# Block 1's routing labels: eight more columns of each routed row, in place of a table with its own 32 scatters and its own load

## The diff under test

Block 1's table gets rows of 264 numbers instead of 256. Column 256 holds the place, column 257 the share, and the six others are zero. xn becomes a view of a tile with 264 columns, so one indirect DMA sends row, place and share together. The two choices of a token need different labels in the same source row; so POOL first sends all 16 transfers of the first choice, waits, rewrites the labels, and sends the 16 of the second. The table of labels, its clearing, its 32 scatters, its load and the copy of the places go away. Block 1 now has a table of its own, cleared tile by tile by SP during block 0's experts, with two transfers per tile: 128 KB of zeros and 128 pieces of 32 bytes with the padding slots' labels. The ring of slot rows has 8 buffers in both blocks. In block 1 the place and the share are read straight from the ring, so that a buffer is free only when the results of its tile have been returned, and SP waits for that (returned) instead of for PE's transposes (xg_ps) before it loads tile j + 8. Padding slots' places now repeat over 4 tiles.

```diff
-XRING = 6
+XRING = 8
+ROW = 264
+UNUSED = 2 * 2048
...
-            sp.wait_ge(s_zrow, 1)
-            sp.dma_start(slots_dram.rearrange("(n p) d -> p n d", p=P),
-                         zrow[:].unsqueeze(1).to_broadcast([P, SMAX, D])).then_inc(s_zeroed, 16)
-
-            sp.wait_ge(tokens_set, 2)
-            sp.dma_start(labels_dram.rearrange("(j p) c -> p j c", p=P), unused_labels).then_inc(labels_cleared, 16)
+            sp.wait_ge(s_zrow, 3)
+            sp.dma_start(slots_dram[0].rearrange("(n p) d -> p n d", p=P),
+                         zrow[:].unsqueeze(1).to_broadcast([P, SLOTS[0], D])).then_inc(s_zeroed[0], 16)
...
+            def clear_slots(j):
+                rows = slots_dram[1][j * P:(j + 1) * P, :]
+                sp.dma_start(rows[:, 0:D], zrow[:]).then_inc(s_zeroed[1], 16)
+                sp.dma_start(rows[:, D:ROW], unused_labels[:, j % YRING, :]).then_inc(s_zeroed[1], 16)
+
             def expert_rows(L):
                 for j in range(SLOTS[L]):
+                    if L == 0:
+                        clear_slots(j)
                     if j + XRING < SLOTS[L]:
-                        sp.wait_ge(xg_ps, tile(L, j + 1))
+                        if L == 0:
+                            sp.wait_ge(xg_ps, j + 1)
+                        else:
+                            sp.wait_ge(returned[j % YRING], 16 * (j // YRING + 1))
                         load_slots(L, j + XRING)
...
             expert_rows(0)
+            for j in range(SLOTS[0], SLOTS[1]):
+                clear_slots(j)
...
-            sp.wait_ge(labels_sent, 16 * 2 * NTOK)
-            sp.dma_start(slot_labels, labels_dram.rearrange("(j p) c -> p j c", p=P)).then_inc(labels_landed, 16)
             first_slots(1)
...
+            def scatter_labelled(together):
+
+                pool.wait_ge(slots_set, 2)
+                pool.wait_ge(s_xn, token(1, NTOK))
+                pool.wait_ge(s_zeroed[1], 32 * SLOTS[1])
+                for r in range(2):
+                    if r:
+                        pool.wait_ge(scattered[1], 16 * NTOK)
+                    pool.wait_ge(labels_set, 2 * r + 1)
+                    pool.iota(labels[:, :, 0].bitcast(U32), [[P, NTOK]], base=r * NTOK * P,
+                              channel_multiplier=1).then_inc(labels_set, 1)
+                    pool.wait_ge(labels_set, 2 * r + 2)
+                    pool.tensor_copy(labels[:, :, 1], share[:, :, r]).then_inc(labels_set, 1)
+                    pool.wait_ge(labels_set, 2 * r + 3)
+                    for t in range(NTOK):
+                        n = r * NTOK + t
+                        if t and n % together == 0:
+                            pool.wait_ge(scattered[1], 16 * n)
+                        scatter_row(1, t, r)
...
-            scatter(1, 4)
-            pool.wait_ge(scattered[1], 16 * 2 * NTOK)
-            pool.wait_ge(ex_set, once(1, 1))
-            pool.iota(own_labels[:, :, 0], [[P, 2 * NTOK]], base=0, channel_multiplier=1,
-                      allow_small_or_imprecise_dtypes=True).then_inc(tokens_set, 1)
-            pool.wait_ge(tokens_set, 3)
-            pool.wait_ge(shares_set, 1)
-            pool.wait_ge(labels_cleared, 16)
-            for n in range(2 * NTOK):
-                if n and n % 8 == 0:
-                    pool.wait_ge(labels_sent, 16 * n)
-                pool.indirect_dma_start(out=labels_dram,
-                                        out_offset=bass.IndirectOffsetOnAxis(ap=slot_of[:, n:n + 1], axis=0),
-                                        in_=own_labels[:, n, :], in_offset=None).then_inc(labels_sent, 16)
+            scatter_labelled(4)
...
                         act.activation(ys1[:, j % YRING, :], PS[6 + j % 2][:, 0:D], ACT.Identity,
-                                       scale=slot_labels[:, j, 1:2]).then_inc(ey_sb, 1)
+                                       scale=xg_rows[:, j % XRING, D + 1:D + 2]).then_inc(ey_sb, 1)
...
-            dve.wait_ge(labels_landed, 16)
-            dve.tensor_copy(returns_to, slot_labels[:, :, 0]).then_inc(returns_set, 1)
```

More of the change, by code:

```diff
@@ L140, in two_block_kernel @@
     SMAX = max(SLOTS)
-    slots_dram = nc.dram_tensor("slots", (SMAX * P, D), F32, kind="Internal").ap()
+    slots_dram = [nc.dram_tensor(f"slots_{L}", (SLOTS[L] * P, (D, ROW)[L]), F32, kind="Internal").ap() for L in range(2)]
     parts_dram = nc.dram_tensor("projection_parts", (NCH, 2, 4, 2, HD, H, SEQ), BF16, kind="Internal").ap()
@@ L645, in _ @@
             pool.memset(zrow[:], 0.0).then_inc(s_zrow, 1)
+            pool.memset(unused_labels[:], 0.0).then_inc(s_zrow, 1)
+            pool.wait_ge(s_zrow, 2)
+            pool.iota(unused_labels[:, :, 0].bitcast(U32), [[P, YRING]], base=UNUSED, channel_multiplier=1)\
+                .then_inc(s_zrow, 1)
+            pool.memset(labels, 0.0).then_inc(labels_set, 1)
             pool.memset(mneg[:], 0.0).then_inc(s_zero, 1)
@@ L654, in _, with scatter_row @@
                       allow_small_or_imprecise_dtypes=True).then_inc(consts_set, 1)
-            pool.memset(unused_labels, 0.0).then_inc(tokens_set, 1)
-            pool.wait_ge(tokens_set, 1)
-            pool.iota(unused_labels[:, :, 0], [[P, SLOTS[1]]], base=2 * NTOK * P, channel_multiplier=1,
-                      allow_small_or_imprecise_dtypes=True).then_inc(tokens_set, 1)
-            def scatter(L, together):
-                pool.wait_ge(slots_set, once(L, 1))
-                pool.wait_ge(s_xn, token(L, NTOK))
+            def scatter_row(L, t, r):
+                at = slot_of[:, r * NTOK + t:r * NTOK + t + 1]
+                pool.indirect_dma_start(out=slots_dram[L], out_offset=bass.IndirectOffsetOnAxis(ap=at, axis=0),
+                                        in_=(xn, xn_rows)[L][:, t, :], in_offset=None).then_inc(scattered[L], 16)
@@ L665, in scatter @@
+            def scatter(together):
+                pool.wait_ge(slots_set, 1)
+                pool.wait_ge(s_xn, NTOK)
                 for n in range(2 * NTOK):
-                    t, r = n // 2, n % 2
                     if n and n % together == 0:
-                        pool.wait_ge(scattered[L], 16 * n)
-                    at = slot_of[:, r * NTOK + t:r * NTOK + t + 1]
-                    pool.indirect_dma_start(out=slots_dram, out_offset=bass.IndirectOffsetOnAxis(ap=at, axis=0),
-                                            in_=xn[:, t, :], in_offset=None).then_inc(scattered[L], 16)
+                        pool.wait_ge(scattered[0], 16 * n)
+                    scatter_row(0, n // 2, n % 2)
@@ L689, in _ @@
             pool.memset(dnl0.bitcast(F32)[:, :, 1, :], 0.0).then_inc(s_zero, 1)
-            pool.wait_ge(s_zeroed, 16)
-            scatter(0, 8)
+            pool.wait_ge(s_zeroed[0], 16)
+            scatter(8)
             pool.wait_ge(scattered[0], 16 * 2 * NTOK)
```

35 lines of the change are left out of this document (12 added, 23 removed).

## The computation

```
scores = sigmoid(xf @ gate_w.T)                    # block 1; block 0: softmax
topv, topi = top_k(scores, 2)
topv = topv / topv.sum(-1)
y = mlp(xf, sw1, sw2, sw3)                         # the shared expert
for e in range(E):                                 # 16 experts
    y += mlp(xf, w1[e], w2[e], w3[e]) * dw[:, e]   # dw: topv where e is chosen, else 0
x = x + s * silu(y)
```

## Baseline

| | us |
|---|---|
| median of 3 runs (lowest, highest) | 719.25 (716.42, 724.07) |
| the profiled execution | 718.41 |
| its span, first to last instruction | 716.7 |
| PE busy in the span | 617.8 (86%) |
| VectorE (DVE) busy | 419.5 (59%) |
| ACT busy | 334.8 (47%) |
| POOL busy | 198.2 (28%) |

### One profiled run, no edit

The page is one execution under the profiler, slowest core; times in us unless marked ns, Lnnn a source line. Parts: engine busy times, 40 slices in busy tenths (PEclk is TensorE's granted clock), DMA queues, the critical chain, the costliest instruction groups (busy, mean ns, idle before and its releaser), DMA issues.

```text
span 716.7 us, 12508 instructions
## 1 busy us (share of the span) xinstructions
PE 617.8 (86%) x4004; PEld 471.2 (66%) x4004; DVE 419.5 (59%) x1069; ACT 334.8 (47%) x711; POOL 198.2 (28%) x219
## 2 busy tenths in 40 slices
PE   5989998999998999999789789887759678999984
PEld 4768887899987876785566556555426346667563
DVE  6466666665553647577857664544113447677567
ACT  2223345666544355523853433432224257778542
POOL 0145620300044404001200034435670004555400
PEclk9799999999999999998999999999778879999998
DMA  9994646343235202435362594697003004444353
GB/s 325 243 124 156 204 135 207 115 126 120 73 109 156 59 2 59 137 70 125 116 138 48 155 189 137 204 242 167 2 1 49 0 23 138 143 153 136 125 184 104
DMA packets 91496, 89.58 MB, mean 125 GB/s; under 512 B 31519, under 2 KB 84018, under 8 KB 89618
## 3 DMA queue, kind: packets, MB, share of 16 engines
q1 hardware_dynamic: 83034, 69.86, 38.2%
q0 software_dynamic: 7888, 18.79, 8.2%
q10 hardware_dynamic: 512, 0.13, 0.1%
HBM read 52.17 MB, written 36.45 MB: 124 GB/s over the span
## 4 chain that ended last, share of the span: by engine, by line
PE 59%; DVE 16%; issue 8%; DMA 6%; another core or an unknown queue 5%; ACT 4%; SPq 1%; POOL 0%; ACTq 0%; DVEq 0%; POOLq 0%
PE bank L1025 8%; PE bank L938 8%; PE bank L1059 5%; PE bank L769 4%; PE bank L1011 4%; PE bank L965 3%; PE bank L862 3%; DVE mneg L2088 3%; PE bank L1107 2%; PE bank L1038 2%; PE bank L981 2%; PE bank L1116 2%; PE bank L814 2%; PE bank L1164 2%
## 5 line engine op out<-in xcount | busy, mean ns | idle before, releaser
L670 POOL DMA_INDIRECT slots<-xn,slot_of x64 | 65.1, 1017 | 139.2 <-DVE slot_of L1853 63.9
L2088 DVE TENSOR_REDUCE mneg<-bank 128x2 f32<-128x512 f32 (+1 forms) x96 | 62.9, 685 | 58.8 <-PE bank L1141 32.1
L683 POOL DMA_INDIRECT rets<-results,slot_of x32 | 33.9, 1058 | 115.0 <-DMA results<-ys 68.8
L1139 PE MATMUL bank<-KS,QS 99*128 99x256 bf16 (+1 forms) x256 | 39.8, 264 | 25.0 <-DVE mneg L2088 13.1
L755 POOL DMA_INDIRECT results_by_token<-ys,logits x47 | 46.0, 978 | 55.1 <-ACT ys L1522 51.1
L1961 DVE TENSOR_TENSOR hf<-bank,sg 128x512 f32<-128x512 f32 x32 | 22.1, 689 | 53.7 <-PE bank L938 46.7
L1990 DVE TENSOR_TENSOR xgl<-bank,xgh 128x256 f16<-128x256 f32 (+1 forms) x86 | 36.4, 424 | 26.8 <-ACT xgh L1499 23.0
L1610 ACT ACTIVATE exps_first_keys<-bank 128x512 f32<-128x512 f32 x64 | 35.4, 599 | 34.8 <-PE bank L1166 20.2
L1139 PEld LDWEIGHTS bank<-KS,QS 99*128 99x128 bf16 x256 | 21.1, 103 | 41.9 <-DVE mneg L2088 18.9
L1471 ACT ACTIVATE sg<-bank 128x512 f32<-128x512 f32 x32 | 19.1, 598 | 58.4 <-PE bank L938 57.2
L1505 ACT ACTIVATE gs<-bank 128x176 f32<-128x176 f32 x86 | 27.4, 318 | 38.6 <-PE bank L1025 34.5
(11 more groups left out here) (237 smaller groups left out, 1671.1 us busy)
## 6 DMA issues: line engine op xcount, KB each, us to landing
xn<-slots SPq DMA_DIRECT2D x86, 128.0 KB
projection_parts<-parts SPq DMA_DIRECT2D x8, 768.0 KB, 3.7
QS<-projection_parts SPq DMA_DIRECT2D x16, 384.0 KB
KS<-projection_parts SPq DMA_DIRECT2D x16, 384.0 KB
slots<-zrow SPq DMA_DIRECT2D x1, 6016.0 KB, 24.5
results<-ys SPq DMA_DIRECT2D x39, 128.0 KB, 1.7
x<-in_x SPq DMA_DIRECT2D x8, 512.0 KB, 6.9
rets<-results_by_token SPq DMA_DIRECT2D x8, 512.0 KB, 8.7
```

What stands on the lines that cost most here:

```text
L670: pool.indirect_dma_start(out=slots_dram, out_offset=bass.IndirectOffsetOnAxis(ap=at, axis=0), in_=xn[:, t, :], in_offset=None).then_inc(s ...
L1139: pe.matmul(bank[:, n * keys:(n + 1) * keys], q[:, h, qt * P:(qt + 1) * P], k[:, h, 0:keys], start=(n == 0), stop=False, skip_group_check= ...
L2088: dve.tensor_reduce(mneg[:, qt, first:first + 2 * heads - 1:2], PS[6 + p % 2][:].rearrange("p (n k) -> p n k", n=heads), AX.X, ALU.max, ne ...
```

## A guess before measuring

The prediction took PE to bound the kernel, with one slow stretch beside the label scatters. It summed 718.41 - 23.5 + 2 - 1 + 1 = 696.9 us, 697.7 for the median, said 698 us; 8-in-10 range 692 to 720.

## Measured

The edit saved 4.0% of the run time.

| | us |
|---|---|
| the kernel before, median of 4 runs (lowest, highest) | 720.27 (716.42, 724.07) |
| the changed kernel, median of 4 runs | 693.88 (685.7, 696.54) |
| ratio | 0.960, 95% interval 0.949 to 0.970 |
| profiled execution before: time / span | 718.41 / 716.7 |
| profiled execution after: time / span | 695.32 / 693.6 |

Both kernels were run again on another chip, with more runs: 689.25 us (6 runs) against 712.16 us (11 runs), ratio 0.970, interval 0.965 to 0.976. I had expected a gain of 22 to 29 us and a ratio between 0.96 and 0.97 of this second comparison. So the change is worth 22.9 to 26.4 us of the medians, and 23.1 us between the two profiled executions.

A forecast was written before the change was run, and what follows sets the result against it.

The forecast's parts named there:

- What bounds the kernel, and where the time is lost: PE is busiest; in block 1's attention one step between transposes of maxima, beside the label scatters, loses 23.5 us.
- I take nearly all, because the stretch begins and ends with them: Block 1's attention: removing the label scatters gains 0 to 23.5 us (47.7 - 24.2) in the slow step; 23.5 entered the sum.
- The rival that the stretch has another cause: Block 1's slow step stays without label scatters, only block 0's 1 us remains: 718 us, chance 0.21.
- the 24 to 28 us that were to show the prediction right: Sign: the step between the last two transposes of maxima in block 1's attention takes this long after the change.
- Which by itself is worth nothing: Freeing POOL of 44.9 us gains nothing itself: only a 3.5 us memset follows before block 1's experts, 50 us later.
- Slot loads near 495, 0 to 4.5 us, 2 taken: Block 1's first eight slot loads start near 495 us instead of 537.64 and delay the maxima: +2 us.
- Ring of eight in block 0, -1: Block 0's experts: tiles 6 and 7 are loaded ahead, so PE's 1.07 us wait for tile 6 goes: -1 us.
- Clears, 0: Clearing block 1's table during block 0's experts: SP's four issues take 1.6 us per 2.1 us tile, so 0 us.
- The rival that they hurt PE: Narrow clears beside block 0's experts hold PE up as labels do, 39 x 0.73 = 28.5 us: 726 us, chance 0.12.
- The ring's new wait, +1: Block 1's experts: buffer return and reload take 11.9 us against 13.15, slack 1.25; cost 0 to 2 us, 1 taken.
- The narrow pieces of the clears: Block 0's experts: 6,016 added pieces of 32 bytes; by the skill's 512 B warning the cost would be the clears rival's.

The follow-up runs named there:

- b_labels_fours: The kernel before, with its label scatters waiting for their landings after every four instead of every eight: 708.3 us, ratio 0.992.
- d_sixteen_singly: The changed kernel with 16 added indirect DMAs of 128 x 8 bytes, each waiting for the landing of the one before: 709.6 us, ratio 0.987.

## Looking back

### Why the prediction came out as it did, point by point

- **What bounds the kernel, and where the time is lost: right.** The one stretch of the earlier trace rows held the whole gain: 24.9 us of 23.1 (the rest of the kernel took 1.8 us more).
- **"I take nearly all, because the stretch begins and ends with them": right, and shown** by putting 32 scatters back (ratio 1.003 and 1.002). The rival that the stretch has another cause fell with it, and with the rival the conclusion that since instructions are fetched ahead, no transfer of labels should hold PE up.
- **The term that was mis-sized is this one.** 23.5 us came from one execution, as 47.7 - 24.2 us, and both numbers vary. The step took 39.1 to 49.5 us in four profiles of the kernel before, and 22.8 and 20.6 us in two of the changed one, under the 24 to 28 us that were to show the prediction right; so the term is 16 to 29 us. The range let it go down to nothing and up to 23.5 and no further, as if the profiled stall were the largest there could be and the step beside it the shortest. That is the failed step: with 5 us more at the low end the range would have held 690. (The bounds that the prediction lists add up to 694 to 708 us, not to 693 to 705, and don't hold 690 either.) How much of the 7.5 us between 697.7 and 690.2 is the stall's size is not shown: the four runs of the changed kernel alone spread from 685.7 to 696.5 us, the two profiled executions differ by 23.1 us where the sum has 21.5, and the second comparison gives 0.970, which is 698 us. That the forecast meets the second so closely is partly luck, since the terms below miss in both directions.
- **"Which by itself is worth nothing" (POOL's 44.9 us): wrong.** The memset behind the label scatters was looked up by when the experts start, 50 us later; but DVE writes into that buffer from 538.4 us on in the changed kernel, and in the kernel before POOL has it ready at 539.2. It was hidden only because the stall delayed everybody. In b_labels_fours, which has the scatters without the stall, it costs PE 13.2 us (17.11 - 3.90).
- **Slot loads near 495, 0 to 4.5 us, 2 taken: the place about right, the cost not seen.** They went out at 499.78, in the last step, which took 22.8 us with them in it where the sum had 24.2 + 2. The two steps before it were 2.3 us longer in sum, but they end before the loads start; one late hand-over of 4.25 us beside the row scatters lies there, and the second profile of the changed kernel has none.
- **Ring of eight in block 0, -1: right**; PE's 1.07 us for tile 6 is not in the changed kernel's rows. **But block 0 was 2.9 us later**, and nothing shows that to be the change: PE's first slot tile came 2.3 us later (110.8 us against 108.5, and 111.2 to 114.1 in the three other profiles of the kernel before), and the wait of 5.8 us beside the gathers is in those three too, with 4.2 to 4.8 us.
- **Clears, 0: right.** SP's four issues took 1.93 us a tile against the 1.6 us and its long issues that I had, inside 2.1 us. The rival that they hurt PE fell: the changed kernel and the one cleared at the start have one ratio, and block 0's experts are no shorter without them (93.6 against 93.1 us).
- **The ring's new wait, +1: harmless, by working that was wrong.** 81.6 us against 81.9 us before, so the term was 0. The loop of 11.9 us mixed 4.9 us that are fixed with four tile times that are not; the slack was right in sign, and a ring of six showed that the price of falling short would have been more than twice what the same working gives.
- **The narrow pieces of the clears.** The Trainium skill's warning about pieces under 512 B ("DMA: Bandwidth & Descriptors", "Specifications"), by which the clears could have cost what the rival says, is neither borne out nor refuted as to their own duration; PE paid nothing for them.

### What to carry to other kernels

When the trace shows an engine that stands still with nothing recorded to wait for, look at what POOL issues: 32 indirect DMAs in groups of eight, put back in two places, cost 26 to 31 us, whatever they carried, and the label scatters in groups of four with a wait between left the step as short as without them. It is no law of every place: block 0's own 32 in eights cost nothing that shows, so look at PE's rows beside them before you pace them. Price a stall by more than one profile before you bound a gain with it, and look for the readers of everything that is queued behind the work that you remove, in the kernel as it will be, not as it is. In a ring whose buffers come free several pipeline stages later, write those stages as multiples of the tile time, not as microseconds.

### What the runs showed of the hardware that I had not expected

Indirect DMAs that POOL starts 1.27 us apart, eight in a row, hold up other engines: in block 1's attention PE comes in bursts 1.2 to 1.4 us apart, and DVE and ACT wait up to 9.4 us there, and up to 13.9 us in the third profile of the kernel before, with no releaser that the profile knows; beside block 0's experts the clock falls to 0.78 behind the gaps, and 32 of them cost 26 us. Beside block 0's attention, at 42 to 94 us, the same spacing costs nothing that shows. Rows of 8 bytes and of 1 KB have the same price. With 2.4 us or more between them, or after four a wait for their landing, the step is as short as with none, though single hand-overs 4 us late are left beside groups of four. 32 plain DMAs of POOL, 0.53 us apart, do nothing of the kind. What it is inside the chip stays open: the traces show late starts of PE and late hand-overs, and do not tell whether PE lacks instructions or its signals are held back. A slow fetch of instructions is not in the trace: in the last step of the kernel before, the queue of the earlier trace rows fetched blocks at 502.86 and 538.40 us, which took 1.6 and 2.0 us, and the page's other instruction queue one of 1.3 us at 522.10. Whether it is the spacing or the number not yet finished that decides was not separated either, since at 2.7 us apart each scatter probably lands before the third starts (an estimate from the median of 2.5 us from issue to landing in d_sixteen_singly).
